# A fused attention and expert block: the order of its first score tiles, and the grouping of its last expert tiles

## The edit

At the beginning, the scores of three steps (twelve tiles) are made in a row, and the next steps, up to the sixth, alternate between two banks. The second pair of modulation products moves from before the scores to behind them, the transposed input moves ahead of the first pair, the input comes by four loads instead of two, VectorE takes the norm statistics of blocks 1 and 2 before the query blocks and those of block 3 beside step 0, and GpSimd spreads the queries first and fills the padding later. Where four tiles are searched together, the first round issues each `match_replace` one tile behind its `max`. At the end, the last step's products stay in PSUM and are normalised from there by VectorE in two halves; the residual goes into the projection's bank by a matmul; routing marks the two largest with a `match_replace` instead of an index search; and the 13 expert tiles are worked in groups of 4, 4, 4 and 1, one bank for each of the two up products, biases added by a matmul, gates written over the first bank. Idle-filling products are taken out in several places (6 to 8 and 3 to 4 in two of them, where they grow).

```diff
...
         def score_bank(st, k):
-            return (pS, pT[:, 0, :], F[:, 1, :], M[:, :])[k] if st < AHEAD else pS
...
-        TAIL_UP = 7
-        TAIL_FIRST = 2
-        TAIL_TURNS = 5
...
-                return F[:, t // 2 % 2, P * (t % 2):P * (t % 2) + w]
-            return (pT[:, 0, :], pT[:, 1, :], pS[:, :], pO[:, :])[t % TAIL_BANKS][:, part * w:part * w + w]
+            return (pS, pT[:, 0, :], F[:, 1, :], M[:, :])[k] if st < FILLED else F[:, 0, :] if st < TWO_BANKS and k % 2 else pS[:, :]
+        GROUPS = ((0, 4), (4, 8), (8, 12), (12, FT))
+        def tail_bank(g, part):
+            n = P * (GROUPS[g][1] - GROUPS[g][0])
+            return ((F[:, 1, :], pO[:, :]), (pT[:, 0, :], pT[:, 1, :]), (F[:, 0, :], pS[:, :]),
+                    (pO[:, 0:P], pO[:, P:2 * P]))[g][part][:, 0:n]
+        def last_products(half):
+            return (pO[:, :], F[:, 0, :])[half][:, 0:PAIR * VW]
+        def tail_tiles(buffer, lo, hi):
+            return buffer[:, lo:hi, :].rearrange("p t c -> p (t c)")
...
-                    pool.memset(buffer[:, h, :, 0:P], value).then_inc(s["padded_keys"], 1)
+            spread(FIRST_BLOCKS, BLOCKS)
             root_1(1, NQ)
             pool.tensor_scalar(nmean1[:, 1:NQ], meanvar1[:, 1:NQ, 0], -1.0, 1.0, ALU.mult, ALU.mult).then_inc(s["nmean1"], 1)
             pool.wait_ge(s["nmean1"], 1)
             for q in range(1, NQ):
                 pool.tensor_scalar(xn1[:, q, :], xin[:, q, :], nmean1[:, q:q + 1], rstd1[:, q:q + 1], ALU.add, ALU.mult)\
                     .then_inc(s["ln1"], 1)
+            for buffer, value in ((SHIFT, MASKED), (LEFT, 0.0)):
+                for h in range(buffer.shape[1]):
+                    pool.memset(buffer[:, h, :, 0:P], value).then_inc(s["padded_keys"], 1)
...
-                            else:
-                                dve.wait_ge(s["search"], search_count(st, r - 1, True, k))
-                            dve.max(TOPV[:, slot, k, 8 * r:8 * r + 8], source(st, k, r)).then_inc(s["search"], 1)
-                            yield
-                        for k in tiles if searched(st) else ():
-                            n = tile_of(st, k)[2]
-                            if r == 0 and k == 0:
-                                after(dve, s["left_done"], selected_count(st - DEEP))
-                            dve.wait_ge(s["search"], search_count(st, r, False, k))
-                            dve.match_replace(out=WORK[:, st % DEEP, k, 0:n], in_to_replace=TOPV[:, slot, k, 8 * r:8 * r + 8],
-                                              in_values=source(st, k, r), imm_value=TAKEN).then_inc(s["search"], 1)
-                            yield
+                        late = 1 if r == 0 and len(tiles) == TILES else len(tiles)
+                        for i in range(len(tiles) + late):
+                            if i < len(tiles):
+                                top(st, tiles[i], r)
+                                yield
+                            if searched(st) and i >= late:
...
             def norm_1(q):
-                if q == 0:
-                    dve.wait_ge(s["x_first"], 16)
-                else:
-                    dve.wait_ge(s["x_rest"], 16)
+                dve.wait_ge(s["x_%d" % q], 16)
                 dve.bn_stats(stats1[:, q, :], xin[:, q, :]).then_inc(s["stat1"], 1)
+                yield
                 dve.wait_ge(s["stat1"], 3 * q + 1)
                 dve.bn_aggr(meanvar1[:, q, :], stats1[:, q, :]).then_inc(s["stat1"], 1)
+                yield
                 dve.wait_ge(s["stat1"], 3 * q + 2)
                 dve.tensor_scalar(veps1[:, q:q + 1], meanvar1[:, q, 1:2], EPS, None, ALU.add).then_inc(s["stat1"], 1)
+                yield
...
+                dve.bn_stats(stats2[:, :], MID).then_inc(s["norm2"], 1)
                 dve.wait_ge(s["norm2"], 1)
-                dve.bn_stats(stats2[:, :], x).then_inc(s["norm2"], 1)
+                dve.bn_aggr(meanvar2[:, :], stats2[:, :]).then_inc(s["norm2"], 1)
                 dve.wait_ge(s["norm2"], 2)
-                dve.bn_aggr(meanvar2[:, :], stats2[:, :]).then_inc(s["norm2"], 1)
-                dve.wait_ge(s["norm2"], 3)
                 dve.tensor_scalar(veps2[:, :], meanvar2[:, 1:2], EPS, None, ALU.add).then_inc(s["norm2"], 1)
                 dve.wait_ge(s["rstd2"], 1)
-                after(dve, s["ln2T_full"], FINAL)
-                dve.tensor_scalar(xn2[:, :], x, meanvar2[:, 0:1], rstd2[:, :], ALU.subtract, ALU.mult).then_inc(s["xn2_done"], 1)
+                dve.wait_ge(s["ln2T_full"], FINAL)
+                dve.tensor_scalar(xn2[:, :], MID, meanvar2[:, 0:1], rstd2[:, :], ALU.subtract, ALU.mult).then_inc(s["xn2_done"], 1)
...
+                dve.match_replace(out=rmark[:, :], in_to_replace=rpair[:, :], in_values=rbias[:, :], imm_value=TAKEN)\
+                    .then_inc(s["pick"], 1)
                 yield
                 dve.wait_ge(s["pick"], 6 * FINAL + 2)
-                dve.scalar_tensor_tensor(out=rhit[:, 1, :], in0=col("iota"), scalar=ridf[:, 1:2],
-                                         in1=rhit[:, 0, :], op0=ALU.is_equal, op1=ALU.add).then_inc(s["pick"], 1)
-                yield
-                dve.wait_ge(s["pick"], 6 * FINAL + 3)
                 dve.wait_ge(s["rwT_full"], FINAL)
                 dve.wait_ge(s["split"], 4 * NC_)
-                dve.tensor_tensor(routed(rw), rparts[:, :, :], rhit[:, 1, :].unsqueeze(1).to_broadcast([P, PARTS, E]), ALU.mult)\
-                    .then_inc(s["rw_done"], 1)
+                dve.scalar_tensor_tensor(out=routed(rw), in0=rmark[:, :].unsqueeze(1).to_broadcast([P, PARTS, E]), scalar=TAKEN,
+                                         in1=rparts[:, :, :], op0=ALU.is_equal, op1=ALU.mult).then_inc(s["rw_done"], 1)
...
                                      op1=ALU.mult).then_inc(s["c_silu"], 1)
             normalise_first()
             first_modulation()
+            in_turn(itertools.chain(norm_1(1), norm_1(2)))
...
                     in1=col("headmask").unsqueeze(2).to_broadcast([P, QH, QL]), op0=ALU.add, op1=ALU.mult)\
                     .then_inc(s["qb_first"], 1)
-            for q in range(1, NQ):
-                norm_1(q)
-            for st in range(STEPS):
+            in_turn(search(0), norm_1(3))
+            for st in range(1, STEPS):
                 in_turn(search(st), beside_search(st))
...
+            def last_outputs(half):
+                raw = last_products(half).rearrange("p (k c) -> p k c", c=VW)
+                dve.wait_ge(s["pv_done"], TILES * LAST + PAIR * (half + 1))
+                dve.reciprocal(rsum[:, LAST % 2, PAIR * half:PAIR * half + PAIR], raw[:, :, OW - 1]).then_inc(s["rsum_done"], 1)
+                dve.wait_ge(s["rsum_done"], LAST + 1 + half)
+                for i in range(PAIR):
+                    k = PAIR * half + i
+                    dve.scalar_tensor_tensor(out=osb[:, LAST % HELD, k, :, :],
+                                             in0=raw[:, i, 0:OW - 1].rearrange("p (e d) -> p e d", e=QH),
+                                             scalar=rsum[:, LAST % 2, k:k + 1],
+                                             in1=col("own").unsqueeze(2).to_broadcast([P, QH, DH]), op0=ALU.mult, op1=ALU.mult)\
+                        .then_inc(s["norm_done"], 1)
...
+            def tail_product(g):
+                dve.wait_ge(s["tail_a"], g + 1)
+                dve.wait_ge(s["tail_up"], 2 * g + 2)
+                u = tail_tiles(last_u, *GROUPS[g])
+                dve.tensor_tensor(u, tail_bank(g, 1), u, ALU.mult).then_inc(s["tail_u"], 1)
+            def tail_silu(g):
+                dve.wait_ge(s["tail_t"], g + 1)
+                h = tail_tiles(last_h, *GROUPS[g])
+                dve.scalar_tensor_tensor(out=h, in0=h, scalar=1.0, in1=tail_tiles(last_u, *GROUPS[g]), op0=ALU.add,
+                                         op1=ALU.mult).then_inc(s["tail_v"], 1)
+            def tail_weigh(g, lo, hi):
+                dve.wait_ge(s["tail_v"], g + 1)
+                dve.wait_ge(s["tail_gate"], g + 1)
+                first = GROUPS[g][0]
+                dve.tensor_tensor(tail_tiles(last_h, lo, hi), tail_tiles(last_h, lo, hi),
+                                  tail_bank(g, 0)[:, P * (lo - first):P * (hi - first)], ALU.mult).then_inc(s["tail_h"], hi - lo)
             in_turn(logits_max(FINAL))
-            in_turn(last_routing(), first_products())
+            in_turn(last_routing())
+            tail_product(0)
             tail_silu(0)
-            for t in range(FT):
-                if t + 1 < FT:
-                    tail_silu(t + 1)
-                tail_weigh(t)
-                if t + TAIL_BANKS < FT:
-                    tail_product(t + TAIL_BANKS)
+            tail_product(1)
+            tail_weigh(0, 0, 4)
+            tail_silu(1)
+            tail_product(2)
+            tail_weigh(1, 4, 8)
+            tail_product(3)
+            tail_silu(2)
+            tail_weigh(2, 8, 10)
+            tail_weigh(2, 10, 12)
```

(191 more changed lines are left out.)

167 lines of the change are left out of this document (59 added, 108 removed).

## What the kernel has to compute

```python
h = _layernorm(x) * (1 + ca) + sa                 # ca, sa, ga, ...: silu(c) @ wmod, clamped for ga and gb
x = x + ga * attn(h)                              # 16 heads of 8, causal, 512 queries
h = _layernorm(x) * (1 + cb) + sb
x = x + gb * ffn(h)

# attn, for each head: q, k, v with biases
scores = where(causal, -inf, q @ k.T / sqrt(8))
keep the 32 largest scores of each row, softmax over them, times v; then @ Wo.T + bo

# ffn: 8 routed experts and a shared one, hidden size 176
scores = softmax(x @ gate_w.T);  the two experts with the largest scores + gate_b, weighed by scores
expert(x) = silu((x @ w1 + b1) * (x @ w3 + b3)) @ w2 + b2
```

## Baseline

| | |
|---|---|
| time, median of 3 runs | 227.88 us (227.61 to 227.96) |
| profiled execution, its own time | 228.26 us |
| its span, slowest core | 226.5 us (223.5 to 226.5 over the cores) |
| VectorE busy | 204.5 us, 90% |
| TensorE matmul busy | 194.4 us, 86% |
| ScalarE busy | 150.1 us, 66% |
| GpSimd busy | 140.4 us, 62% |
| chain that ended last | VectorE 77%, TensorE 15%, issue 3%, DMA 2%, ScalarE 2% |

### Its profile

One profiled execution on the slowest core, in us unless ns is written; L12 is line 12 of the kernel. 1 busy time (PEld: TensorE's weight loads), 2 busy tenths in 40 slices (PEclk: granted clock), 3 DMA queues, 4 the chain that ended last, 5 costly groups with the idle time before them and its releaser, 6 DMA issues.

```text
span 226.5 us, 5189 instructions; the slowest of 8 cores (223.5 to 226.5 us)
## 1 busy us (share of the span) xinstructions
PE 194.4 (86%) x1476; PEld 165.0 (73%) x1476; DVE 204.5 (90%) x817; ACT 150.1 (66%) x459; POOL 140.4 (62%) x324
## 2 busy tenths in 40 slices
PE   5999899977989999999796896987998987687895
PEld 4997777665758887778575675766897877676783
DVE  3388999999999999999999999999999999963585
ACT  2247687747888878866795777576777594841581
POOL 3950999999873883767644844546849839851200
PEclk9999999999999999999999999999999999799999
DMA  5795000000000000000000000000000000000000
GB/s 116 155 253 198 3 0 4 0 0 1 4 0 3 0 0 4 1 1 3 0 0 4 12 1 0 3 0 1 3 1 1 14 0 0 3 0 0 16 1 12
DMA packets 3670, 4.65 MB, mean 21 GB/s; under 512 B 643, under 2 KB 3231, under 8 KB 3642
## 3 DMA queue, kind: packets, MB, share of 16 engines
q1 hardware_dynamic: 3210, 4.00, 6.6%
q10 hardware_dynamic: 432, 0.32, 0.7%
HBM read 4.06 MB, written 0.26 MB: 19 GB/s over the span
## 4 chain that ended last, share of the span: by engine, by line
DVE 77%; PE 15%; issue 3%; DMA 2%; ACT 2%; POOL 0%; ACTq 0%; DVEq 0%
DVE WORK L746 41%; DVE TOPV L739 33%; PE F L1146 2%; DMA w_wmod_cols<-in_wmod_cols 2%; PE pO L1210 1%; PE pS L1168 1%; PE pY L1416 1%; PE pT L1321 1%; PE pT L1403 1%; DVE S L881 1%; PE pT L1141 1%; PE pY L1146 1%; PE pT L1404 1%; ACT LEFT L953 1%; ACT S L925 0%
## 5 line engine op out<-in xcount | busy, mean ns | idle before, releaser
L746 DVE MATCH_REPLACE8 WORK<-TOPV,WORK 128x48 f32<-128x48 f32 (+29 forms) x180 | 78.2, 453 | 0.0
L739 DVE MAX8 TOPV<-WORK 128x8 f32<-128x48 f32 (+29 forms) x180 | 72.0, 456 | 0.0
L1210 PE MATMUL pO<-VX,PT 128*128 128x128 f32 x320 | 49.2, 289 | 1.4 <-ACT PT L961 1.0
L1168 PE MATMUL pS<-KT,QB 128*128 128x128 f32 (+24 forms) x116 | 41.0, 435 | 8.0 <-ACT S L925 6.7
L1210 PEld LDWEIGHTS pO<-VX,PT 128*128 128x128 f32 x320 | 41.2, 194 | 3.4 <-ACT PT L961 3.1
L941 ACT ACTIVATE SHIFT<-S,NMAX 128x16 f32<-128x16 f32 (+31 forms) x64 | 29.5, 508 | 1.0
L1183 PE MATMUL pT<-w_ident,SHIFT 128*128 128x128 f32 x156 | 28.9, 286 | 0.0
L961 ACT ACTIVATE PT<-pT 128x128 f32<-128x128 f32 (+3 forms) x64 | 27.3, 431 | 1.1 <-PE pT L1198 1.0
L953 ACT ACTIVATE LEFT<-WORK 128x48 bf16<-128x48 f32 (+29 forms) x60 | 23.0, 427 | 6.9 <-DVE WORK L746 6.8
L739 DVE MAX8 TOPV<-S 128x8 f32<-128x16 f32 (+31 forms) x64 | 25.1, 439 | 2.4 <-ACT S L925 2.2
L925 ACT ACTIVATE S<-pS 128x80 f32<-128x80 f32 (+29 forms) x58 | 23.2, 399 | 6.0 <-PE pS L1169 5.6
(11 more groups left out here) (215 smaller groups left out, 412.0 us busy)
## 6 DMA issues: line engine op xcount, KB each, us to landing
w_w<-in_w SPq DMA_DIRECT2D x3, 832.0 KB
w_wmod_cols<-in_wmod_cols ACTq DMA_DIRECT2D x2, 128.0 KB, 4.7
xres<-in_x SPq DMA_DIRECT2D x4, 64.0 KB, 2.9
out<-osum SPq DMA_DIRECT2D x4, 64.0 KB, 1.6
xin<-in_x SPq DMA_DIRECT2D x1, 192.0 KB, 5.1
w_sel<-in_sel SPq DMA_DIRECT2D x1, 175.5 KB
w_wmod_rows<-in_wmod_rows SPq DMA_DIRECT2D x1, 128.0 KB
xin<-in_x SPq DMA_DIRECT2D x1, 64.0 KB, 2.2
```

The lines of the kernel that those rows point to most:

```text
L739: dve.max(TOPV[:, slot, k, 8 * r:8 * r + 8], source(st, k, r)).then_inc(s["search"], 1)
L746: dve.match_replace(out=WORK[:, st % DEEP, k, 0:n], in_to_replace=TOPV[:, slot, k, 8 * r:8 * r + 8], in_values=source(st, k, r), imm_value ...
L1168: pe.matmul(bank[:, 0:wide], QB[:, j, :, :], KT[:, g, 0:wide], start=True, stop=False)
L1210: ins = pe.matmul(pO[:, VW * k:VW * k + VW], PT[:, H % 2, P * c:P * c + P], VX[:, c, k % NG, :], start=c == 0, stop=c == blocks - 1)
```

## On the chip

Run time went down by 1.4%.

The changed kernel takes 224.72 us, median of 4 runs (224.4 to 225.2), beside 227.92 us of the kernel before (4 runs, 227.61 to 227.96). The ratio is 0.9858, 95% interval 0.9833 to 0.9883: faster by 3.2 us, inside the predicted range and 2.1 us above the predicted likeliest time.

The account below looks back on a forecast made before the run. VectorE's search was taken to bound the kernel from about 12 to 201 us. From 227.9 us, 2.2 us for the beginning and 3.1 us for the end gave 222.6 us, 8 times in 10 between 220.9 and 225.0.

Parts of the forecast that it names:

- 2.2 us for the beginning: Start of the kernel: search starting about 1.2 us earlier, plus score-tile gaps shrinking by about 1.0 us.
- 3.1 us for the end: Last stage: 0.8 us for an earlier start of the expert tiles plus 2.3 us saved in the tiles themselves.
- VectorE's search bounds the kernel: From about 12 us to 201 us, VectorE's search was taken to set the kernel's time.
- an earlier first search: Two norm blocks move into VectorE's wait for the queries; search starts about 1.2 us earlier, net of the third block.
- fewer gaps: Idle before late score tiles shrinks by about 1.0 us with twelve made in a row; step four may still wait.
- leaves its work as it is: The change was taken to leave VectorE's search work from about 12 to 201 us as it is.
- The expert tiles in groups of four: Last stage: 0.6 us per pass over four tiles, 0.45 us a tile in place of 0.84 us, saving 2.3 us.
- 5.9 us of passes and 2.6 us of waits: Thirteen expert tiles: 5.9 us of passes, and some 2.6 us of waits between VectorE and ScalarE in a coarser pipeline.
- I count 0.8 us for an earlier start of the expert tiles: Before the expert tiles: a 0.30 us add and a copy of the last products go, routing is shorter; 0.8 us.
- The strongest way to the other side: Last stage at TensorE's lower clock with stalls, beginning's gain lost to step four: near 228.8 us; slower by over 0.2%: 0.04.

## Review

### Why the total held and its terms did not

The main cause of the measured outcome: the search starts and refills earlier. With the changed beginning alone the kernel takes 225.26 us, 2.6 us below the kernel before on the same chip; with the changed end alone it takes 227.47 us, 0.4 us below it. More than half of the gain hangs on two filling products more in TensorE's first row: with those alone taken out again the changed kernel took 226.42 us instead of 224.72 us. The norm blocks, the modulation products, the banks and the staggered round weren't tried apart; what they bring together is read from the trace. On the slowest cores the 3.7 us between the spans add up as 2.1 us of earlier query blocks, 3.0 us from there to the fourth step, 2.3 us lost in the middle and 0.8 us at the end.

The prediction had 2.2 us for the beginning and 3.1 us for the end, 5.3 us in all; 3.2 us came. Point by point:

- That VectorE's search bounds the kernel held. On every core of the changed kernel that doesn't stop, it takes 172.6 us from the second round of the fourth step to the last `match_replace`; before, 172.4 to 172.6 us.
- The beginning was to gain 2.2 us by an earlier first search and fewer gaps. From the first query block to the second round of the fourth step the slowest cores took 18.81 us before and 15.77 us after, so this mechanism gave 3.0 us: 1.7 us ahead of the first search, for which 1.2 us was forecast, and 1.4 us in the gaps behind it, for which 1.0 us was. On the other cores it gave 2.5 to 2.7 us. The mechanism was right and its size somewhat small.
- What the sum left out there: the query blocks themselves come earlier, at 7.45 us instead of 9.59 us on the slowest cores. The prediction didn't read TensorE's own pace at the start. Before, on the slowest core, TensorE stood 1.7 us ahead of its first modulation products, until the load of their weights had landed, and then took 1.19 us for four of them; now it starts them 0.4 us sooner and takes 0.66 us. From their start to the query blocks it took 4.0 us before and takes 2.3 us now. With the two extra filling products taken out, six cores of eight were at 8.6 to 9.0 us. With the loads put back in their old order and the filling products kept, the query blocks came at 7.7 to 8.4 us and the kernel took 225.2 us (224.3 to 226.0), so the filling row is the larger part and the loads' part isn't settled.
- What the sum left out in the middle: 2.3 us of the slowest core's gain go again. The step that failed is that the change "leaves its work as it is" from 12 to 201 us. VectorE's own work is the same, but the work woven in beside it doesn't keep its distances. On the slowest core the search is 5.2 us earlier by the fourth step. GpSimd's outputs for the first chunk's gather are 4.9 us earlier, since it works without a pause ahead of them, and TensorE is ready for the gather 5.7 us earlier. So TensorE waits 1.41 us there, where it waited 0.56 us. On four cores its clock falls to half, the gather takes up to 3.78 us instead of 2.05 us, and VectorE stops 1.3 to 2.15 us for the router's maximum. Six filling products in that wait removed the stop on all cores and brought 223.62 us; GpSimd's outputs came no earlier.
- The expert tiles in groups of four were to save 2.3 us. They take 9.02 us instead of 11.15 us, 2.1 us less, and a pass over four tiles took the 0.6 us of the estimate. This step was right, with one slip in its sum: 5.9 us of passes and 2.6 us of waits against the 11.15 us would save 2.7 us; the 2.3 us of the forecast comes out only if the last operation of 0.3 us is left out of the 11.15 us.
- "I count 0.8 us for an earlier start of the expert tiles" is the step that failed at the end. Behind the last `match_replace` they start 1.34 us later on the slowest core (13.76 against 12.42 us), a swing of 2.1 us. From the end of the last products to the first expert product the shorter routing and the missing add save 0.34 us, less than half of the 0.8 us, but the products end 1.68 us later. The prediction read which operations go, and not what the new order does to TensorE's queue. A wait that only the bank of the last step's second half needs stands in front of the first tile's products and stops TensorE for 1.02 us. A product is placed ahead of transposes that ScalarE waits for. And TensorE is at half clock until 1.5 us behind the last `match_replace`, on other cores up to 3.5 us. With the wait and the product both put back the kernel takes 222.78 us, and the products end 4.2 us behind the last `match_replace`, as before the change; the expert tiles then start 0.4 us sooner than before it. Which of the two counts more wasn't tried.
- The total stayed in range in part by luck, because a gain of 2.1 us and two losses of 2.3 us and 2.1 us that weren't foreseen partly cancel. That the kernel with its end in the old order takes 222.78 us, near the forecast 222.6 us, is luck too: the earlier query blocks are in it, and the stop in the middle on three cores. Filling products at the gather and the old order together weren't run.
- The strongest way to the other side named the two mechanisms, the lower clock and stalls between engines, and put them in the last stage with groups waiting for one another. They came, but ahead of the expert tiles and at 42 us. From 200 us on the slowest core's clock was 1.00. The fourth step lost 0.30 us to waiting and no more.

The page "TensorE: Matmul & The Clock Gate" of the Trainium skill says in Part 1, under "What's actually happening", that the slow state is the default and that activity releases it. The trace agrees in both places: TensorE's wait of 1.41 us goes with the fall near 42 us, with filling products in it no core fell there, and one idle microsecond at the end goes with a later return. That four cores had the same wait and no fall isn't explained by any run here.

### What to carry to other kernels

When the bottleneck engine starts earlier, the engines beside it don't all come earlier by as much: here the search won 5.2 us, TensorE 5.7 us and GpSimd 4.9 us. Look for the places where one waits for another; where TensorE waits, it may lose its clock as well and cost more than the wait (a wait of 1.4 us, then 1.7 us more for one gather). Before a stage is made shorter, list what stands in the queue of the engine in front of it between the last input and the first output; a wait belongs at the first instruction that needs it, and work that others wait for goes first. Filling products are worth a run of their own: two more of them at the start were worth 1.7 us here, and six in a wait of TensorE 1.1 us.

### What the runs showed of the hardware

The granted clock in the records doesn't show TensorE's pace in the first microseconds. Windows of the kernel before, core 3:

```profile
5.00:10.00 5.00, 4.41 (x21) 4.44 (x22) 0.64 (x4) 1.18 (x3) 4.86 (x15) 1.00 0.69 166
```

It says 1.00, while four modulation products took 1.19 us there and 0.66 us in the changed kernel, and filling instructions ran at 0.24 us each (12 in 2.93 us) where others of the same form later ran at 0.13 us (8 in 1.05 us). Durations of like instructions are the better witness there. The same page of the Trainium skill warns, under "Seeing it yourself", that the clock gate's trace events were seen to be unreliable on trn2, and this case agrees with it.

The cores of one run don't fall together: of eight cores with the same program, four lost their clock at 42 us and four didn't, though TensorE's wait there was 1.41 to 1.48 us on all of them. Two of the other four fell later, between 50 and 55 us (0.70 and 0.72), with no stop of VectorE. Of variants with the same wait, two cores of eight fell at 42 us with the changed beginning alone, three with the old order at the end, two with the shorter filling row, and none with the loads put back, where six cores had this wait. The time is that of the slowest, so a loss that strikes any one core counts in full.
